# Down projection of a ternary feed-forward layer: plain product against seven block products in two halves of the features

## The edit

The down projection gets the form of the gate and up units. The 5632 intermediate features are divided in two parts of 22 tiles (11 pairs), and a down unit computes one pair of output tiles (256 features) for 1024 tokens from one part, as seven products of eleven matmuls: 8 units for each part and half of the tokens. For that VectorE forms sums and differences of the hidden blocks (`h_sums`), so a part's hidden activations are stored as seven blocks for each pair of tiles. The gate and up units of a part come right before its down units. The results of the two parts go to two scratch tensors; x is added to the second by accumulating DMAs from DRAM to DRAM at the start of attention, and attention adds the second where it added x. The background tasks are divided anew: token tiles lie in down units and also in gate and up units, absolute sums and two passes of the token work (normalise, round) move from VectorE to ScalarE, and four normalised token tiles go through a scratch tensor until the next half begins. The space of the software DMA descriptors is set to 4096.

```diff
-    nc = bass.Bass("TRN2", target_bir_lowering=False)
+    nc = bass.Bass("TRN2", target_bir_lowering=False, dynamic_dma_scratch_size=4096)
...
-    dn_w = din("dn_w", [NDT, 128, IFF])
+    dn_w = din("dn_w", [NDT, 2, 128, IFF // 2])
...
-    res_scr = scratch("res_scr", [NDT, 128, TOWN], F32)
+    res_scr = scratch("res_scr", [2, NDT, 128, TOWN], F32)
+    xn_scr = scratch("xn_scr", [4, 128, D], BF16)
...
-    NP1 = NIT // 2
+    PP = NIT // 4
+    NDU = NDT // 2
     funits = [("c", 0, 0, m, tc) for tc in range(2) for m in "gu"]
-    funits += [("s", 0, a, m, 0) for a in range(1, NP1) for m in "gu"]
-    funits += [("d", 0, h, "d", 0) for h in range(NDT)]
-    funits += [("s", 1, a, m, 0) for a in range(NP1) for m in "gu"]
-    funits += [("d", 1, h, "d", 0) for h in range(NDT)]
+    for half in range(2):
+        for part in range(2):
+            funits += [("s", half, a, m, part) for a in range(PP * part, PP * (part + 1))
+                       for m in "gu" if half or a]
+            funits += [("d", half, x, "d", part) for x in range(NDU)]
     NU = len(funits)
     kind_f = [u[0] for u in funits]
-    EX = 4
-    D0 = kind_f.index("d")
-    Q1 = D0 + NDT
-    D1 = Q1 + 2 * NP1
...
+    task_at, k_of = {}, {"S": 0, "Q": 0}
+    for j in range(4):
+        task_at[DA0 + 2 * j] = ("T", 12 + j)
+        task_at[DB0 - 1 + 2 * j] = ("T", 8 + j)
+        task_at[DB0 + 2 * j] = ("L", 12 + j)
+        task_at[DA1 + 2 * j] = ("T", 20 + j)
+    for j in range(5):
+        task_at[GB0 + 7 + 3 * j] = ("T", j)
+    for j in range(7):
+        task_at[Q1 + 1 + 3 * j] = ("T", (5, 6, 7, 16, 17, 18, 19)[j])
+        task_at[GB1 + 1 + 3 * j] = ("T", 24 + j)
+    task_at[DB1] = ("T", 31)
+    kinds = ["S"] * 27 + ["Q", "S"] * 11 + ["S", "S"] + ["Q"] * 13
+    for U in range(6, NU):
+        if kind_f[U] == "s" and U not in task_at and kinds:
+            kd = kinds.pop(0)
+            task_at[U] = (kd, k_of[kd])
+            k_of[kd] += 1
+    s_slots = [U for U in sorted(task_at) if task_at[U][0] == "S"]
+    SC1, SC2 = s_slots[23] + 3, s_slots[39] + 4
...
-            hdnT = sb("hdnT", [128, NIT, HT], BF16, st)
...
+            HX = sb("f_hx", [128, PP * 7 * 512], BF16, st)
+            H = HX[:].rearrange("p (a b c) -> p a b c", b=7, c=512)
+            HB = {"11": 0, "21": 1, "12": 2, "22": 3}
...
+            raw = [sb(f"f_raw{i}", [128, 2 * PP * 2 * 128], BF16, st) for i in range(2)]
+            sum1 = XBf[:, 28672:28672 + 2 * PP * 128]
+            m4 = XBf[:, 31488:32512].bitcast(F32)
+            sum2 = [sb(f"f_sum2{i}", [128, 2 * PP * 128], BF16, st) for i in range(2)]
+            sum3 = sb("f_sum3", [128, PP * 128], BF16, st)
+            sgs = sb("f_sg", [128, 2048], BF16, st)
+            sg = {w: sgs[:, 512 * n:512 * (n + 1)] for n, w in enumerate(("11", "12", "21", "22"))}
+            m134 = sb("f_m134", [128, 512], F32, st)
+            ros = sb("f_ro", [128, 4, 512], F32, st)
...
+            def right(U, product):
+                if kind_f[U] == "s":
+                    return {"4": X21, "3": X12, "2": X11, "5": X22, "1": P1, "7": P5, "6": P4}[product]
+                return H[:, :, {"4": 1, "3": 2, "2": 0, "5": 3, "1": 6, "7": 5, "6": 4}[product]]
...
+                        dst = pair_of(U).rearrange("p t a b -> p t (a b)")
+                        for j in range(2):
+                            if kd == "d":
+                                src = dn_w[2 * x + j, part]
                             else:
+                                src = gu_w[2 * x + j, "gu".index(m)]
+                            e.dma_start(out=dst[:, j], in_=src
+                                        ).then_inc(s_w[2 * buf_of(U)[0] + j], 16)
...
+                    def res_store(U, w):
+                        half, x, part = funits[U][1], funits[U][2], funits[U][4]
+                        h, tc = 2 * x + int(w in ("21", "22")), int(w in ("12", "22"))
+                        e.wait_ge(s_fa, fin_a[(U, w)])
+                        lo = half * HT + tc * 512
+                        e.dma_start(out=res_scr[part, h, :, lo:lo + 512], in_=ro[w]
+                                    ).then_inc(s_rs[w], 16)
...
+                        n = depth(U)
+                        landed(t, U, 0)
+                        landed(t, U, 1)
+                        w1, w2 = pair_of(U)[:, 0], pair_of(U)[:, 1]
+                        if U in enters:
+                            L = 2 * PP * half + PP * (part + 1) - 1
+                            t.wait_ge(s_hd, 3 * L)
                             bank_free(U, 0)
+                            product(bank(U, "21")[:], w2[:, n:2 * n], right(U, "4"), True, False, 0, n - 1)
+                            tail_of(U - 1)
+                            bank_free(U, 1)
+                            product(bank(U, "12")[:], w1[:, 0:n], right(U, "3"), True, False, 0, n - 1)
+                            t.wait_ge(s_hd, 3 * L + 2)
+                            product(bank(U, "21")[:], w2[:, n:2 * n], right(U, "4"), False, False,
+                                    n - 1, n).then_inc(s_grp, 1)
+                            product(bank(U, "12")[:], w1[:, 0:n], right(U, "3"), False, False,
+                                    n - 1, n).then_inc(s_grp, 1)
+                            t.wait_ge(s_hd, 3 * L + 3)
+                        else:
+                            if kd == "s" and x < 2:
+                                t.wait_ge(s_xs, (13, 34)[half])
+                            bank_free(U, 0)
+                            product(bank(U, "21")[:], w2[:, n:2 * n], right(U, "4"), True, False
+                                    ).then_inc(s_grp, 1)
+                            if kd == "s" and x < 2:
                                 t.wait_ge(s_xs, (14, 34)[half])
                             bank_free(U, 1)
+                            product(bank(U, "12")[:], w1[:, 0:n], right(U, "3"), True, False
+                                    ).then_inc(s_grp, 1)
+                        t.wait_ge(s_s4, quad_no[U])
+                        t.wait_ge(s_i1, quad_no[U])
+                        product(bank(U, "21")[:], two(sum1_of(U))[:, 1], right(U, "2"), False, True
+                                ).then_inc(s_grp, 1)
+                        if seven(U - 1) and U not in enters:
+                            tail_of(U - 1)
+                        if U in norm_u:
+                            j = norm_u[U]
+                            nl = load_no[U]
+                            t.wait_ge(s_bl[nl % 2], 16 * (nl // 2 + 1))
+                            if j == 0:
+                                t.wait_ge(s_sw, 1)
+                            transposes(8 + 2 * j, xw[nl % 2][:].bitcast(BF16))
+                        if U in kprep:
+                            if U == DB1 + 2:
+                                t.wait_ge(s_sw, 2)
+                            k_tokens(kprep[U][0])
+                        t.wait_ge(s_sd, seed_no[(U, "E")])
+                        product(bank(U, "12")[:], two(sum1_of(U))[:, 0], right(U, "5"), False, True
+                                ).then_inc(s_grp, 1)
+                        if U in norm_u:
+                            t.wait_ge(s_xnb, 8 + 4 + norm_u[U] + 1)
+                            transposes(8 + 2 * norm_u[U] + 1, xnb)
+                        if U in kprep and kprep[U][1] is not None:
+                            k_tokens(kprep[U][1])
+                        t.wait_ge(s_i3, quad_no[U])
+                        product(bank(U, "11")[:], sum3_of(U).rearrange("p (a b) -> p a b", b=128),
+                                right(U, "1"), False, False).then_inc(s_grp, 1)
+                        if U == SC1 or U == SC2:
+                            t.wait_ge(s_acc, 1 if U == SC1 else 2)
+                            if U == SC2:
+                                t.wait_ge(s_ev0, 16)
+                            t.matmul(pmean, ones, acc[:], start=True,
+                                     stop=True).then_inc(s_pm, 1)
+                    k_tokens(7)
+                    tail_of(NU - 1)
...
-                    def down(U, tc):
-                        h = funits[U][2]
-                        a.wait_ge(s_grp, done_at(U, tc))
-                        k = (U - D0 if U < D1 else U - D1 + NDT)
-                        if k >= 2:
-                            a.wait_ge(s_rs[k % 2], 16 * (k // 2))
-                        if k in (0, 1, NDT, NDT + 1):
-                            V = (D0 if k < 2 else D1) - 1
-                            a.wait_ge(s_grp, after[(V, "6")])
-                        a.activation(ro[k % 2][:, tc * 512:(tc + 1) * 512], bank(U, tc)[:],
-                                     AF.Identity, scale=c_ds[:, h:h + 1]).then_inc(s_fa, 1)
+                    def down(U, w):
+                        h = 2 * funits[U][2] + int(w in ("21", "22"))
+                        a.wait_ge(s_grp, done_at(U, w))
+                        if down_no[U]:
```

(194 more changed lines are left out.)

657 lines of the change are left out of this document (268 added, 389 removed).

## What the kernel has to compute

```python
# x: [4, 4096, 2048]; gate_w, up_w: [5632, 2048], down_w: [2048, 5632], all ternary
xn = layernorm(x)

def bitlinear(x, W):
    sw = mean(abs(W)) + 1e-05
    Wq = clip(round(W / sw), -1, 1) * sw
    sx = 127 / clip(max(abs(x), axis=-1), 1e-05, None)
    xq = clip(round(x * sx), -128, 127) / sx
    return einsum('bsd,od->bso', xq, Wq)

def ffn(x):
    g = einsum('th,ih->ti', x, gate_w) * gate_s
    u = einsum('th,ih->ti', x, up_w) * up_s
    hdn = silu(g) * u
    return einsum('ti,hi->th', hdn, down_w) * down_s

# attn: bitlinear q, k, v; 16 heads over 4 key heads; rope; causal softmax; bitlinear Wo
x = x + attn(xn) + ffn(xn)
```

## The kernel as it stood

| | us |
|---|---|
| median of 3 runs | 2989.91 (2989.78 to 2993.29) |
| the profiled execution's own time, its span (slowest core, core 0) | 2988.3 |
| spans of all cores | 2979.2 to 2988.3 |
| TensorE matmul busy | 2911.2 (97%) |
| VectorE busy | 1554.4 (52%) |
| ScalarE busy | 1138.1 (38%) |
| GpSimd busy | 439.6 (15%) |
| DMA queue of GpSimd (weights of the feed-forward layer), share of 16 engines' span | 32.7% |
| DMA queue of SyncE | 31.8% |

### Its profile

The page is one execution under the profiler, slowest core; times in us unless marked ns, Lnnn a source line. Parts: engine busy times, 40 slices in busy tenths (PEclk is TensorE's granted clock), DMA queues, the critical chain, the costliest instruction groups (busy, mean ns, idle before and its releaser), DMA issues. The chain is left out here.

```text
span 2988.3 us, 48872 instructions; the slowest of 8 cores (2979.2 to 2988.3 us)
## 1 busy us (share of the span) xinstructions
PE 2911.2 (97%) x17348; PEld 1480.4 (50%) x17348; DVE 1554.4 (52%) x2200; ACT 1138.1 (38%) x1262; POOL 439.6 (15%) x508
## 2 busy tenths in 40 slices
PE   5999999999999999999999999999988999999998
PEld 3444444444444444444444445445445566666663
DVE  6667766545436666666434345546656433333222
ACT  4222222233222222232122213222256668788880
POOL 0000001100001011101000012323310221111123
PEclk9999999999999999999999999999999999999999
DMA  7788877688888767776689757768742554443257
GB/s 174 168 173 173 176 170 148 142 172 181 182 188 173 190 141 180 159 179 139 161 206 232 194 174 271 253 227 314 262 141 78 147 127 117 114 96 79 72 135 205
DMA packets 137561, 508.87 MB, mean 170 GB/s; under 512 B 15600, under 2 KB 15984, under 8 KB 121968
## 3 DMA queue, kind: packets, MB, share of 16 engines
q0 software_dynamic: 49392, 158.88, 32.7%
q1 hardware_dynamic: 81600, 315.42, 31.8%
q10 hardware_dynamic: 6336, 31.46, 2.9%
HBM read 564.42 MB, written 79.69 MB: 216 GB/s over the span
## 5 line engine op out<-in xcount | busy, mean ns | idle before, releaser
L494 PE MATMUL f_pb<-hdnT,f_raw 128*128 128x512 bf16 x2816 | 611.0, 379 | 0.0
L1506 ACT ACTIVATE keep<-a_psc 128x1024 bf16<-128x1024 f32 x544 | 555.4, 1024 | 143.1 <-PE a_psc L1478 118.1
L421 PE MATMUL f_pb<-keep 128*128 128x512 bf16 x2064 | 469.3, 381 | 3.6 <-DVE keep L767 3.6
L494 PEld LDWEIGHTS f_pb<-hdnT,f_raw 128*128 128x128 bf16 x2816 | 274.8, 98 | 328.5
L1457 PEld LDWEIGHTS a_pv<-vaug,keep 128*128 128x128 bf16 x4352 | 290.7, 98 | 134.9 <-issue 22.3
L1457 PE MATMUL a_pv<-vaug,keep 128*128 128x129 bf16 x4352 | 338.7, 220 | 6.8 <-DVE keep L1634 6.1
L1478 PE MATMUL a_psc<-qw,kT 128*128 128x512 bf16 x1088 | 325.6, 381 | 6.4 <-PEq L1029 4.8
L421 PEld LDWEIGHTS f_pb<-keep 128*128 128x128 bf16 x2064 | 202.5, 98 | 249.4 <-issue 7.7
L421 PE MATMUL f_pb<-keep,f_raw 128*128 128x512 bf16 x1360 | 307.4, 379 | 1.7 <-DMA f_raw<-gu_w 1.7
L1112 PE MATMUL k_pg<-keep 128*128 128x512 bf16 x1280 | 283.0, 379 | 1.9 <-PEq L293 1.9
L554 ACT ACTIVATE f_arena<-f_pb,c_gs 128x512 bf16<-128x512 f32 x133 | 91.1, 687 | 466.1 <-PE f_pb L421 445.9
(11 more groups left out here) (152 smaller groups left out, 3131.6 us busy)
## 6 DMA issues: line engine op xcount, KB each, us to landing
f_raw<-gu_w POOLq DMA_DIRECT2D x174, 512.0 KB, 8.0
keep<-tern SPq DMA_DIRECT2D x140, 512.0 KB, 6.3
f_xw<-at_w SPq DMA_DIRECT2D x64, 1024.0 KB, 11.2
f_xw<-x_perm SPq DMA_DIRECT2D x32, 1024.0 KB, 11.8
f_raw<-dn_w POOLq DMA_DIRECT2D x64, 512.0 KB, 8.7
qw<-tern SPq DMA_DIRECT2D x48, 512.0 KB, 4.8
res_scr<-keep SPq DMA_DIRECT2D x32, 512.0 KB, 8.0
xq_scr<-keep SPq DMA_DIRECT2D x32, 512.0 KB, 13.5
```

Of the source, the lines that this page charges most:

```text
L421: mm = t.matmul(out, wt[:, dt, :], xb[:, dt, :], start=(fresh and dt == 0), stop=(last and dt == 7), skip_group_check=True)
L494: mm = t.matmul(bank(U, tc)[:], wt[:, it, :], hdnT[:, j * 16 + it, tc * 512:(tc + 1) * 512], start=(j == 0 and it == 0), stop=(j == 2 and ...
L1506: a.activation(pp[n % 4][:], psc[n % 2][:], AF.Exp).then_inc(s_exp, 1)
```

## Timing with the edit

Run time went up by 1.5%.

| | before | changed | ratio of the two |
|---|---|---|---|
| median us, same chip | 2990.65 | 3037.82 | 1.015 [1.0134, 1.0166] |
| spans of the cores, us | 2979.2 to 2988.3 | 2989.1 to 3038.4 | |
| mean granted TensorE clock | 0.997 to 0.998 | 0.985 to 0.991 | |
| start of the projections to keys, us | 1732.9 to 1741.4 | 1733.9 to 1764.6 | |
| from there to the end of the core's span, us | 1246.9 (core 0) | 1255.2 (core 4), 1273.8 (core 6) | |

The forecast was 2928 us. The changed kernel is 1.5% slower than before. It does leave out the matmuls: the count of weight loads goes from 17348 to 16996, 352 fewer. All cores are slower than 2914 us, which 76.4 us less would have given, and they have drawn apart.

The account below looks back on a forecast made before the run. TensorE was taken as the limit in the feed-forward stage: 76.4 us saved by fewer matmuls, 24 us of stalls back, half perhaps hidden (12 to 24 us), summed as 2990 - 76 + 14 = 2928 us, range 2911 to 2960.

Parts of the forecast that it names:

- The matmuls saved: Down projection: 2464 matmuls in place of 2816, 352 fewer at 0.217 us each, 76.4 us less on the path setting the end.
- The stall of token units: Gate and up units with a token tile: ScalarE's passes and table switches delay copies, 1 us for each of 19 tiles.
- The entries to the down parts: At each of the four entries from gate and up units to a down part, a stall of 0.7 us.
- The extra result tensor costs nothing: Early attention: the extra result tensor and its addition to x run beside DMA engines 0.46 busy and should cost nothing.
- The way to a slower kernel that I named: Down units: each waits 3 us for weights or sums, DMA engines already 0.80 busy; about 3010 us; slower given 0.05.

## Afterwards

### Why the prediction was wrong

The saving was forecast at 352 matmuls of 0.217 us, 76.4 us, on the path that sets the end, with 12 to 24 us of new stalls: 2928 us, against 2990.65 us before. Measured: 3037.82 us, 1.015 [1.0134, 1.0166] of the time before. So some 124 us came back instead of 14. (The sum took 14 of a stated 12 to 24, whose middle is 18; that is 4 us of it.) The main cause is that the change put work of other engines in front of TensorE in two places. In the feed-forward stage, ScalarE's square roots of the token tiles switch its table in the middle of gate and up units: without the switches (the root computed as an identity) the kernel took 3002.31 us, 1.25% less. At the start of attention, sixteen 1 MB additions of x from DRAM to DRAM fill the DMA engines: without them (x left out) it took 3007.27 us, 1.0% less. Without both it took 2970.34 us, 0.9931 [0.9915, 0.9948] of the kernel before, so together these two are 65 us (2.19%), the difference between a small gain and a loss. The other 56 us, down to the 2914 us that the matmuls alone would have given, are read from a trace (last paragraph of this section), and no run took them out.

- **The matmuls saved: right.** Weight loads fall from 17348 to 16996, and TensorE's busy time in the feed-forward stage from 1672.6 us to 1611.0 us (a core with all its records). That is 61.6 us, with 362 matmuls fewer in the window read, which are 78.6 us; the missing 17 us went to matmuls at the lower clock.

- **The stall of token units: the mechanism was right, the size was the step that failed.** I named ScalarE's passes and both switches in front of the copy, and put the stall at 1 us for each of 19 tiles in gate and up units (by the diff there are 20), 19 us, half of it perhaps hidden. The waits for ScalarE's copy of product 4 are 45.6 to 56.2 us a core, up to 5.2 us long. The size of 1 us was not worked out from the row of steps that a copy stands behind, though ScalarE as a whole has time (755 us busy of 1674). At the end of one such unit of the trace VectorE's statistics end at 669.62 us, then come a table load (1.28 us), the root, the way back through VectorE, a pass of 2.09 us, the second load (1.28 us), a Silu and a copy, and the copy that TensorE needs starts at 677.77, some 8 us later; TensorE had by then been out of other work for most of 4.58 us. The two loads are 2.6 us of these 8. The stage holds 45 loads, 57.7 us of ScalarE; without the switches the waits fall to 14.0 to 18.9 us a core, and the kernel by 37 us. The Trainium skill, "ScalarE: Activation LUTs", section "What ACT_TABLE_LOAD costs", puts a load at about 1283 ns and a drain of 1380 ns beside it; the trace agrees with the load (1283 ns) and shows no drain here, as the pass ends at 675.39 us, the load starts at 675.41 and the Silu at 676.71. The Trainium skill's table "Rules for kernel authors" on the same page says to do all of one table set before switching, and the change went against it: in the same stretch the kernel before had three loads.

- **The lower clock after a wait: left out of the forecast.** After a wait of 4.58 us eight matmuls took 3.19 us in place of 1.89. The mean granted clock of the cores is 0.985 to 0.991 against 0.997 before. Over the feed-forward stage it cost some 17 us on one core. It goes with the waits: in the kernel without switches and without the additions of x it is back at 0.993 to 0.996. The two speeds are the levels of 1.2 and 2.4 GHz that the Trainium skill gives in "TensorE: Matmul & The Clock Gate", section "What's actually happening".

- **The entries to the down parts: 0.7 us each was forecast.** The waits for VectorE's seed of the unit before (the partial result that it puts into a PSUM bank), most of which stand there, are 8 to 11 us a core in five waits. Three of the four entries waited 0.9 to 1.5 us on the slowest core. The longest wait, 5.5 us, is at the first entry to the second part, with a token tile in the unit just before: there the seed waits behind ScalarE's copy, and that behind the normalising pass. The switches are not the main reason: without them these waits are still 10.5 to 12.9 us a core.

- **The extra result tensor costs nothing: wrong, 30 us.** I took room on the DMA engines, 0.46 busy on the mean of attention, for no cost. The room was there (0.46 busy in the first 44 us before the change too), but the sixteen additions run four at a time through the first 250 us, and the loads that TensorE needs share the engines with them. There the engines are 0.93 busy for 44 us and 0.81 for the next 210, the query weights land in 9.5 us where they took 4.8, the results in 19.4 where they took 6.4, and TensorE works 207.6 of 254 us where it worked 234.7. With the additions left out it worked 234.96 us again, and the loads landed in 4.3 and 5.5 us.

- **The way to a slower kernel that I named: not what happened.** I named a wait of 3 us in every down unit, for weights or sums, because the DMA engines are full. VectorE kept up and weights were on time (one wait of 2.2 us on one of the cores). Half of the cores have one wait of 8 to 9 us for a result copy held by its store. With the switches and the additions left out and only one eighth of the first part's results stored, those waits shrank to at most 4.3 us in all on a core, and the kernel was no faster (0.9956 [0.9924, 0.9989] of the time before, against 0.9931 [0.9915, 0.9948] with all stores).

- **What token tiles in down units would do.** With 15 of the tiles moved there from gate and up units, the waits for the copy fell to 20 to 30 us, and the kernel took 3052.43 us, 1.0184 [1.016, 1.0209]: the result copies and the transposes of rounded tokens now waited for DMAs instead. The DMA engines were 0.84 to 0.95 busy in the down units of that run, 0.71 to 0.96 in those of the changed kernel on the same core. That full engines made these waits is read from the trace and was not tested.

Still open: without the switches and the additions, the trace of the slowest core accounts for 54.5 of the last 56 us, with 44.2 us of idle time and 10.3 us of slow matmuls more than before in the feed-forward stage. The largest waits are for ScalarE's copy (20.4 us), the seeds (11.2 us) and one result copy (9.7 us); no run took them all out. Nor is it shown why the cores differ by up to 20 us in that stage.

### What to carry to other kernels

Work moved from a stage with slack to one where the matrix engine's units are short has to be priced by the longest row of steps between two products, not by an engine's busy share; write that row down for one unit, with table loads and both ways between engines in it. Where ScalarE gets tiny operations of another table amid its main function, look for a form that needs no switch: here 45 table loads, 57.7 us of ScalarE's own time, cost the kernel 37 us. DMA engines that are half free can still cost time: sixteen large background transfers took the room, and the small loads beside them took two and three times as long. Ask which load the matrix engine waits for while they run. Spreading them over a longer stretch is the next thing to try; no run here did.

### What the runs showed of the hardware that was not expected

- A 1 MB accumulating DMA from DRAM to DRAM, four under way at a time, lands in 23.2 us on the median (14.3 to 50.4) on the slowest core, and 512 KB loads beside it land in twice the time (9.5 us, against 4.8 us in the kernel before and 4.3 us with the additions left out).
- A wait of 4.58 us of TensorE is followed by matmuls of half speed, 3.19 us for eight in place of 1.89. Behind a wait of 9.7 us on another core 22 matmuls took 6.25 us, where the same group takes 4.91 without a wait.
- ScalarE's table load takes 1283 ns and the next operation starts at once; the load shows in the trace as an instruction of the line that needs the table.
